# Four context products in a row behind the third projection, each in a PSUM bank of its own

### Which function is being tuned?

```python
for l in range(L):                      # L = 2
    m_left  = einsum('bsh,oh->bso', h, W_left[l])
    m_right = einsum('bsh,oh->bso', h, W_right[l])
    u_left  = einsum('bih,bjh->bij', h, m_left) / temper
    u_right = einsum('bih,bjh->bij', h, m_right) / temper
    u = u_left * adj_tri + u_left * diag_mask + u_right * swapaxes(adj_tri, 1, 2)
    delta_exp_u = exp(u) * adj
    attention = delta_exp_u / (sum(delta_exp_u, axis=2, keepdims=True) + 1e-10)
    h_lin = einsum('bsh,oh->bso', h, W_lin[l]) + b_lin[l]
    ctx = matmul(attention, h_lin)
    h = relu(layer_norm(ctx, ln_a[l], ln_b[l]))
return layernorm(x + h)
```

### What was edited?

In units 1 to 30 the four contexts stand in a row behind projection 2; each has its own bank (`ps_c`, `ps_v[1]`, and the two `ps_u`), and in the last unit the pairs stay where they are but use four banks too. The waits of each context follow the banks, and behind projection 5 TensorE waits for the copies before those banks are written again. ScalarE makes the four copies in a row behind the high part of projection 2; VectorE takes the four statistics in a row behind the low part of projection 2, and the transposes and splits of the next h move between the earlier parts. In two of the branches the aggregate goes ahead of the low part of projection 3 or h is turned earlier.

```diff
@@ -116,9 +116,7 @@
 
         def c_bank(q, k):
 
-            if k == NU:
-                return ([ps_c] + ps_n)[q]
-            return ps_v[1] if k == NU - 1 and q % 2 else ps_c
+            return ([ps_c] + ps_n if k == NU else [ps_c, ps_v[1]] + ps_u)[q]
 
 
         d_x = [sem(f"d_x{s}") for s in range(2)]
@@ -460,7 +458,11 @@
                     else:
                         need(pe, pool_vlo, 4 * (k - 1) + q + 1)
                     need(pe, act_vhi, 4 * (k - 1) + q + 1)
-                    need(pe, act_c, 4 * (k - 1) + (max(0, q - 1) if k == NU - 1 else q if this else 0))
+                    need(pe, act_c, 4 * (k - 1))
+                    if this and q == 1:
+                        need(pe, dve_vb, 4 * k + (4 if late(k) else 2 if after else 1))
+                    if this and q >= 2:
+                        need(pe, dve_um, 2 * (k - 1) + q - 1)
                     product3(c_bank(q, k)[:, 0:HV], (e_hi[:, q, :], e_lo[:, q, :], v_hi[pb][:, q, :],
                                                      v_lo[pb][:, q, :]), True, True).then_inc(pe_c, 1)
 
@@ -533,21 +535,17 @@
                     values(1)
                 values(2)
                 projection(0)
-                if before:
-                    context(0)
                 if late(k):
                     values(3)
                 projection(1)
-                if before:
-                    context(1)
                 projection(2)
                 if before:
-                    context(2)
+                    for q in range(G):
+                        context(q)
                 projection(3)
-                if before:
-                    context(3)
                 projection(4)
                 projection(5)
+                need(pe, act_c, 4 * k)
                 if not late(k):
                     values(3)
                 scores(0, (0, 1))
@@ -724,14 +722,12 @@
                 v_high(2)
                 if late(k):
                     n_high(0)
-                    c_copy(0)
                     v_high(3)
                     n_high(1)
-                    c_copy(1)
                     n_high(2)
-                    c_copy(2)
+                    for q in range(G):
+                        c_copy(q)
                     n_high(3)
-                    c_copy(3)
                     normalize(2)
                     n_high(4)
                     normalize(3)
@@ -745,17 +741,15 @@
                     return
                 if this_shuffles(k):
                     n_high(0)
-                    c_copy(0)
                     n_high(1)
-                    c_copy(1)
+                    h_next(0)
                     n_high(2)
-                    c_copy(2)
+                    for q in range(G):
+                        c_copy(q)
                     if final is not None:
                         final_apply(0, final)
                         final_apply(1, final)
-                    h_next(0)
                     n_high(3)
-                    c_copy(3)
                     h_high(0)
                     h_next(1)
                     n_high(4)
@@ -1065,19 +1054,17 @@
                         residual(1, final)
                     n_low(0)
                     v_bias(3)
-                    stats(0)
                     if final is not None:
                         residual(2, final)
                     n_low(1)
-                    stats(1)
                     if final is not None:
                         residual(3, final)
                         final_scalars(final)
                     n_low(2)
-                    stats(2)
+                    for q in range(G):
+                        stats(q)
+                    aggregate()
                     n_low(3)
-                    stats(3)
-                    aggregate()
                     if final is not None:
                         final_shift(final)
                     layernorm_scalars()
@@ -1102,18 +1089,16 @@
                         residual(3, final)
                         final_scalars(final)
                     n_low(0)
-                    stats(0)
+                    h_turn(0)
                     n_low(1)
-                    stats(1)
+                    h_turn(1)
                     if final is not None:
                         final_shift(final)
-                    h_turn(0)
-                    h_turn(1)
                     n_low(2)
-                    stats(2)
                     h_turn(2)
+                    for q in range(G):
+                        stats(q)
                     n_low(3)
-                    stats(3)
                     aggregate()
                     adj_turn()
                     h_split(0)
@@ -1139,19 +1124,15 @@
                 x_turn(g, 0)
                 x_turn(g, 1)
                 n_low(0)
-                if before:
-                    stats(0)
+                x_turn(g, 2)
                 n_low(1)
-                if before:
-                    stats(1)
-                x_turn(g, 2)
+                h_split(0)
                 n_low(2)
                 if before:
-                    stats(2)
-                h_split(0)
+                    for q in range(G):
+                        stats(q)
                 n_low(3)
                 if before:
-                    stats(3)
                     aggregate()
                 h_split(1)
                 if k == 0:
```

### Where does the old version spend its time?

The page is one execution under the profiler, slowest core; times in us unless marked ns, Lnnn a source line. Parts: engine busy times, 40 slices in busy tenths (PEclk is TensorE's granted clock), DMA queues, the critical chain, the costliest instruction groups (busy, mean ns, idle before and its releaser), DMA issues.

```text
span 839.0 us, 13377 instructions
## 1 busy us (share of the span) xinstructions
PE 816.9 (97%) x4492; PEld 742.0 (88%) x4492; DVE 685.4 (82%) x1378; ACT 477.7 (57%) x852; POOL 403.1 (48%) x404
## 2 busy tenths in 40 slices
PE   8999999999999999999999999999999999999991
PEld 7988999998899998899998899998899998899880
DVE  5767688879888887888979888887988978888787
ACT  5555554747547475564757547475664747546633
POOL 2433364445646445464445646445464545546333
PEclk9999999999999999999999999999999999999996
DMA  9800402403242150423303242150423314051002
GB/s 237 220 14 1 88 14 60 117 18 72 89 89 88 32 129 22 84 89 72 105 21 76 81 89 89 39 131 15 82 88 76 102 22 115 29 125 39 32 8 75
DMA packets 126436, 62.35 MB, mean 74 GB/s; under 512 B 98976, under 2 KB 126112, under 8 KB 126368
## 3 DMA queue, kind: packets, MB, share of 16 engines
q1 hardware_dynamic: 126368, 61.50, 28.8%
HBM read 37.88 MB, written 12.58 MB: 60 GB/s over the span
## 4 chain that ended last, share of the span: by engine, by line
PE 91%; DVE 2%; POOL 2%; issue 2%; ACT 1%; DMA 1%; SPq 0%; POOLq 0%; ACTq 0%; DVEq 0%
PE ps_n L388 15%; PE ps_n L390 15%; PE ps_n L389 15%; PE ps_v L388 7%; PE ps_v L390 7%; PE ps_v L389 7%; PE ps_u L388 5%; PE ps_u L390 5%; PE ps_u L389 5%; PE ps_c L389 2%; PE ps_c L388 2%; PE ps_c L390 2%; DMA y_out<-in_L_gnn_W_right_dram 1%; POOL v_lo L1205 1%; POOL e_lo L1198 0%
## 5 line engine op out<-in xcount | busy, mean ns | idle before, releaser
L1205 POOL TENSOR_TENSOR v_lo<-vb,v_hi 128x384 fp32r<-128x384 f32 x127 | 131.5, 1036 | 144.5 <-ACT v_hi L606 144.5
L620 ACT ACTIVATE n_hi<-ps_n 128x512 fp32r<-128x512 f32 x192 | 114.5, 596 | 141.6 <-PE ps_n L390 141.5
L857 DVE TENSOR_TENSOR n_lo<-ps_n,n_hi 128x512 fp32r<-128x512 f32 x192 | 131.6, 686 | 75.4 <-ACT n_hi L620 75.1
L388 PE MATMUL ps_v<-wlinT_hi,hT_hi 128*128 128x384 f32 x384 | 129.3, 337 | 0.6 <-DVE vb L844 0.5
L1217 POOL TENSOR_TENSOR std<-mv,half 128x4 f32<-128x4 f32 x32 | 39.1, 1223 | 188.0 <-DVE mv L872 188.0
L390 PE MATMUL ps_v<-wlinT_hi,hT_lo 128*128 128x384 f32 x384 | 128.8, 335 | 0.0
L389 PE MATMUL ps_v<-wlinT_lo,hT_hi 128*128 128x384 f32 x384 | 128.6, 335 | 0.0
L606 ACT ACTIVATE v_hi<-vb 128x384 fp32r<-128x384 f32 x128 | 66.6, 521 | 83.1 <-DVE vb L844 82.8
L390 PE MATMUL ps_n<-hT_hi,wL_lo 128*128 128x512 f32 x288 | 113.1, 393 | 0.0
L389 PE MATMUL ps_n<-hT_lo,wL_hi 128*128 128x512 f32 x288 | 112.9, 392 | 0.0
L388 PE MATMUL ps_n<-hT_hi,wL_hi 128*128 128x512 f32 x288 | 112.6, 391 | 0.3 <-DVE wL_lo L808 0.3
(11 more groups left out here) (127 smaller groups left out, 1871.1 us busy)
## 6 DMA issues: line engine op xcount, KB each, us to landing
x_in<-in_x_dram SPq DMA_DIRECT2D x60, 192.0 KB, 3.9
out_dram<-y_out SPq DMA_DIRECT2D x15, 768.0 KB, 6.5
x_res<-in_x_dram SPq DMA_DIRECT2D x14, 768.0 KB, 5.5
h_full<-c_sb SPq DMA_DIRECT2D x224, 48.0 KB, 2.0
adjT<-in_adj_dram SPq DMA_DIRECT2D x64, 64.0 KB, 3.6
adj_in<-in_adj_dram SPq DMA_DIRECT2D x16, 256.0 KB, 2.9
x_in<-in_x_dram SPq DMA_DIRECT2D x3, 768.0 KB, 4.9
c_sb<-in_L_gnn_W_left_dram SPq DMA_DIRECT2D x2, 576.0 KB, 6.9
```

The lines of the kernel that those rows point to most:

```text
L388: nc.tensor.matmul(dst, s_hi, m_hi, start=first, stop=False)
L620: nc.scalar.activation(n_hi[:, ch, :, side, :], ps_n[o % 3][:, :].rearrange("p (q i) -> p q i", q=G), ACT.Copy).then_inc(act_nhi, 1)
L857: nc.vector.tensor_tensor(n_lo[:, ch, :, side, :], ps_n[o % 3][:, :].rearrange("p (q i) -> p q i", q=G), n_hi[:, ch, :, side, :].bitcast(F32),
L1205: nc.gpsimd.tensor_tensor(v_lo[n % 2][:, q, 0:H], vb[:, q % 2, :], v_hi[n % 2][:, q, 0:H].bitcast(F32), ALU.subtract)\
```

### What were the times without the change?

| | |
|---|---|
| median of three executions | 840.87 us |
| profiled execution: its own time | 840.75 us |
| its span in the trace | 839.0 us |
| TensorE (PE) busy | 816.9 us, 97% |
| VectorE (DVE) busy | 685.4 us, 82% |
| ScalarE (ACT) busy | 477.7 us, 57% |
| GpSimd (POOL) busy | 403.1 us, 48% |
| mean granted TensorE clock | 0.99 of full speed |
| TensorE in the chain that ended last | 91% |

### Did it help?

The edit hardly moved the run time (-0.15%).

The changed kernel takes 839.07 us (median of 19 executions, 838.38 to 840.20) against 840.34 us for the kernel before (19 executions, 839.75 to 841.18), 1.27 us less; the ratio is 0.9985 with a 95% interval of 0.9978 to 0.9991. The forecast was 839.7 us, 1.2 us less than before. Executions of one kernel lie up to 1.8 us apart, more than the gain, so what follows rests on the times of single stages.

The account below looks back on a forecast made before the run. The prediction took TensorE, busy 97% of the span, as the bound. From 840.9 us it took 0.9 us for fewer returns to projections and 0.3 us for transposes, giving 839.7 us, range 837.3 to 842.0 us.

Parts of the forecast that it names:

- What bounds the kernel: Whole kernel: TensorE, busy 97% of the span, with only a few microseconds of idle and the matrix work unchanged.
- Returns to projections: Projections behind contexts: three fewer returns per unit, at most 0.04 us each, 3.6 us over 30 units; a quarter counted, 0.9 us.
- A row of contexts saves nothing by itself: Contexts on TensorE: 0.54 us singly against 0.535 us each for two in a row, so no gain counted.
- Transposes wait less in unit 30: Transposes for the last normalization: statistics end earlier, aggregate precedes a subtraction; 0.3 us of the 0.5 us wait won.
- nothing new is waited for: Copies and banks: copies of half a microsecond keep pace with contexts, and banks are free in time; no new wait.
- The sum: Whole kernel: 840.9 us less 0.9 us for returns and 0.3 us for transposes gives 839.7 us.
- The way to the other side: Scores wait 0.1 us in each of 30 units, behind a delayed fourth-projection split: 843.9 us; slower by over 0.2% 0.14.

### Why was the prediction right, and where its reasons failed?

**The main cause.** The gain is time that TensorE's own stream of products lost at the changes between 512-column projections and 386-column contexts, without any wait in the trace. The kernel works in units, each with its projections and contexts; units 3 to 29 of the 32 became 1.32 us shorter together (677.19 to 675.87 us), and the medians fell by 1.27 us. The 14 odd units among them became 0.107 us shorter each and the 13 even ones 0.013 us longer. Unit 30 took 0.19 us back; the rest of the difference is in the opening, which differed by 1.0 us up to unit 1 between two kernels that are alike up to there. With contexts single again and only the four banks kept, the kernel took 840.14 us (1.0001 of the kernel before) and those units lasted 677.19 us again. With two pairs of contexts instead of one row they lasted 676.72 us. With the old lists of ScalarE and VectorE but the row kept, every stage of TensorE up to the scores had the time of the changed kernel to the ns. So it is the order of TensorE's own products, not the banks, the waits for copies, or what runs beside. What that order gives depends on addresses: when the two buffers of the values, which the contexts read, were exchanged in the changed kernel, its odd and even units changed places.

**What bounds the kernel: right.** TensorE was taken as the bound, with the same matrix work and only a few microseconds of idle to win. It stayed busy for 97% of the span, and of its idle time only 0.85 us before and 1.24 us after lay in units 1 to 31; the rest lies in the opening (2.3 us) and the final step (19.0 us).

**Returns to projections, 0.9 us: size roughly right, reason wrong.** The prediction took 0.04 us as the most that a return from a context to a projection could cost, for three returns fewer per unit, and counted a quarter of the sum because the slower projection runs while VectorE, ScalarE and GpSimd are busiest. In place of 0.9 us, units 3 to 29 gained 1.32 us. The load beside it is not the cause. Projection 1 of an odd unit stood behind a context before and behind a projection after; these are its two windows (us, busy time of PE, PEld, DVE, ACT and POOL, granted clock, DMA share, GB/s):

```profile
244.31:246.39 2.08, 2.08 (x11) 1.70 (x10) 2.01 (x8) 0.70 (x2) 1.97 (x3) 1.00 0.34 77
```

```profile
243.15:245.19 2.04, 2.04 (x11) 1.69 (x10) 1.94 (x8) 0.60 (x1) 2.04 (x3) 1.00 0.36 77
```

VectorE, GpSimd and the transfers are about as busy in both, the granted clock is 1.00 (2.4 GHz) in both, and only the projection behind a context takes 2.08 us. That the quarter came near is chance. The 0.04 us was read in an odd unit, where projections 1 to 4 ran 0.108 us over 4 x 2.040 us and lost 0.082 of it; in an even unit the same projection 1 took 2.048 us, and there the four lost only 0.002 us, while the row became 0.019 us dearer. With the two buffers of the values exchanged, the changed kernel's odd units went from 25.007 to 25.060 us and its even ones from 25.060 to 25.007.

**A row of contexts saves nothing by itself: right.** Four contexts went from 2.142 to 2.121 us in odd units and from 2.127 to 2.146 in even ones, which all but cancel.

**Transposes wait less in unit 30, 0.3 us, and nothing new is waited for: the second half failed.** The transposes there, for the last normalization, went from 2.50 to 2.12 us, 0.38 less; 0.14 of it is the wait that the trace marks (0.546 to 0.403 us), the rest lies between their starts. But in that unit the fourth values product stood behind projection 0 and context 0, and waited for VectorE's bias addition. From the start of projection 0 to the end of that product took 4.77 us before and 4.78 us after: context 0 had filled 0.53 us of the wait, and now that time is idle. These are the waits in the timeline of the kernel before and of the changed one:

```profile
771.49 0.44 PE L388 MATMUL ps_v<-wlinT_hi,hT_hi 128*128 128x384 f32 x1 [0.30 <-DVE vb L844]
```

```profile
769.82 0.45 PE L386 MATMUL ps_v<-wlinT_hi,hT_hi 128*128 128x384 f32 x1 [0.84 <-DVE vb L833]
```

The context is paid for later, so the unit became 0.19 us longer (28.26 to 28.45 us) instead of 0.3 shorter. With single contexts in four banks it lasted 28.25 us.

**The sum, 1.2 us: near the 1.27 us measured by luck.** The first term was too small (0.9 against 1.32 us), and the second had the wrong sign (0.3 us won against 0.19 lost); the two misses offset each other.

**The way to the other side, 843.9 us: it did not happen, but something close to it would without the new lists.** The prediction feared that copies, statistics and transposes of h, as the change orders them, would hold back the split of the fourth projection until the scores wait. With copies behind the high part of projection 2, the scores kept their 4.31 us. When the row is made on TensorE alone, with the old interleaved lists of ScalarE and VectorE, the kernel took 850.22 us: ScalarE stood 4.02 us at the copy of context 0 with the high part of projection 1 behind it, and the scores grew from 4.31 to 4.76 us in odd units.

The Trainium skill says of the queues of ScalarE and VectorE that they are strictly first in, first out ("TensorE: Matmul & The Clock Gate", section "Architectural detail: the array is 16× 32×32, not 1× 128×128"). The trace of that kernel agrees for ScalarE: the high part of projection 1 started about 3.2 us after its projection was done, right behind the copy that ScalarE had stood 4.02 us for.

**What stays open.** What in TensorE, or in the way its operands reach it, takes the time at a change of product, and what about the addresses of the values sets it, was not tried. Nor was the kernel before run with the buffers exchanged.

### What carries over to other kernels?

When an engine is busy 97% of the time, waits no longer show what is to be won: compare the start-to-start times of the same stage behind different neighbours, and try stages of one shape in a row rather than interleaved with another, counting nanoseconds per change. Look at more than one unit: here odd units gained 0.107 us and even ones nothing. When a product is moved on TensorE, move its consumers in the other engines' lists by the same amount, or what stands behind them is held back (here 1.1% against a gain of 0.15%). And look whether the piece that is moved was filling a wait where it stood.

### What did the runs show of the hardware?

Projections are products of 512 columns, values of 384 and contexts of 386. A projection's nine matmuls start 226.7 ns apart (2040 / 9), but behind another kind of product they first run through one fixed series of steps, most of them slower. Mean start-to-start times in ns, from the traces (232 and 233 stand for the same step of about 232.5):

```
projection 0, behind values (after, odd)    229 233 236 224 231 236 228 232 231
projection 3, behind the row (after, even)  228 235 233 236 224 231 236 228 232
projection 3, behind the row (after, odd)   226 236 228 232 231 227 227 227 227
projection 1, behind a context (before, odd) 233 224 231 236 228 232 231 227 232
projection 1, behind a context (before, even) 228 227 227 227 227 227 227 227 233
```

It is the same series, entered at different places, by the stage before it: behind the row of contexts the place goes with the address of the values, as the exchange of their buffers showed. A pass from near its start costs 40 to 50 ns (2081 - 2040 = 41 ns for projection 0; 2084 + 2044 - 2 x 2040 = 48 ns for the two projections behind the row in even units); the last matmul before a context adds 4 to 6. This repeats to within 1 ns over 13 or 14 units, and it was the same to the ns with the old lists of ScalarE and VectorE.

The Trainium skill gives 512 / 2.4 + 2.5 ns, about 216 ns, as the gap of an isolated matmul of 512 columns at the full clock, and about 131 ns in a stream of weight loads and matmuls ("TensorE: Matmul & The Clock Gate", section "Back-to-back issue gap"). The trace agrees with neither: the measured 226.7 ns is 13.3 ns above 512 / 2.4, and the values (384 columns, 173.3 ns) and scores (256 columns, 120 ns) show the same 13.3 ns, so here, with fp32r operands and a new weight load for every matmul, the measurement decides.
